# Cross-attention layers on one core: stacked Q and K rows laid six partitions apart, waits by head groups, five shared PSUM banks, a new list schedule

## The chip, the cores and the metric

One core of a Trainium2 chip runs the whole program. The metric is device time in microseconds (us) of one execution; several executions of the same program give a median. The profile is one further execution, recorded by the hardware profiler.

## The reference

Input x has shape (4, 1024, 256): four batches of 1024 tokens. Two layers follow each other; all matrix products are in float32.

```
# layer 0
n1 = layernorm(x);  q, k, v = split(n1 @ qkv_w.T)          # 16 heads of 16
keep = sigmoid(router(block means of k)) > 0.5             # 16 blocks of 64 tokens, from batch 0
s = q k / 16, NEG where a block is not kept, -inf above the diagonal
x = x + softmax(s) v @ sa_out_w.T + b
x = x + cross_attention(layernorm(x), ctx)                 # 16 heads of 16, 77 context rows
x = x + relu(layernorm(x) @ ff_w1.T + b) @ ff_w2.T + b     # 256 -> 1024 -> 256
# layer 1
x = layernorm(cross_attention(x, ctx) + x)                 # 16 heads of 64, 77 context rows
```

## The kernel before, in words

A first part (to about 154 us) multiplies the weights of both cross-attentions with the context and computes which blocks are kept. The main part then runs, for each of the four batches, four kinds of work that overlap between batches:

- **Splitting (names LX, LN1, LT1, QKV, HI, RE, MI, LO, STK).** For each half of a batch (512 tokens) the normalised input is transposed into x1T, and QKV makes four tiles of 128 features by 512 tokens (i = 0 to 3: two of Q, two of K) and four of V. Each Q or K tile is split into three bf16 parts, high, middle and low: HI (ScalarE, L1197) rounds, RE (VectorE, L1327) subtracts, MI (ScalarE, L1200) rounds, LO (VectorE, L1330) subtracts and rounds. STK (SyncE, L965) then copies the parts by DMA into the stacks QS and KS: a tile holds 8 heads, and each of six slots takes one part, 16 rows by 8 heads by 512 tokens, from 128 partitions of the tile into 16 partitions of the stack, so an STK is six DMAs of 128 KB. Two buffers of parts alternate: HI of tile n waits until STK of tile n-2 has landed. All buffers of this step lie in the tile U, which later holds the exponentials of the scores: the first exponentials of a batch wait until every STK of that batch has landed (L1208 to L1212).
- **Self-attention (MAX, MSP, MT, MD, S, VAL, EVO, OT).** A batch has eight groups w: two halves of the queries times four groups g of four heads. MAX (PE L1048, VectorE L1336) computes scores once to find row maxima; MD (L970) brings the maxima by DMA into two rows of QS; S (PE L1066, ScalarE L1213) computes scores with the maximum already subtracted, and takes exponentials; VAL (L1081) multiplies with V. One matmul over 97 or 99 rows of QS and KS sums all six products of parts. Before MAX and S, TensorE waits for all four STK of each half that it reads (`stack_done`, L1041 to L1043 and L1058 to L1060).
- **Tiles of 128 tokens, eight per batch.** Output projection, cross-attention 0 (SC0 scores, EX0 exponentials L1251, NM0, PT0, PV0, CO0), feed-forward, and cross-attention 1 (SC1, EX1 and so on), with normalisations between them; every tile is stored at the end (L973).

**What sets the order.** `program_ops` lists every step with its engine, an assumed duration, an extra latency and what it waits for. `program_orders` is a list scheduler: it repeatedly takes the step that can start first, with a small weight (0.003) on a due time from `group_due`, and writes down one fixed order per engine. On the chip each engine follows its order and waits on semaphores; an instruction that waits holds up everything behind it on its engine. The planner also assigns PSUM banks: bank 7 for VAL, banks 0 and 1 for S, 2 and 3 for the scores SC0 and SC1, and 4 to 6 for all else. A step that takes a bank waits until its last user has been read.

```python
op("sp", "STK", b, hf, i, 1.5, ("dve", "LO", b, hf, i), lat=2.5)       # the plan's price of an STK, L190
...
dst, slots = ((QS, Q_SLOTS), (KS, K_SLOTS))[x]                         # L962
for slot, part in enumerate(slots):
    sp.dma_start(dst[slot * DH:(slot + 1) * DH, t, f * 8:(f + 1) * 8, :],
                 parts[:, n % 2, part, :]).then_inc(stacked[n % 2], 16)
```

Of the kernel before, what the change touches and what calls it, by code (L numbers as in the profile page):

```python
# [31 lines left out]
P = 128  # L32
B, S, D = 4, 1024, 256
# [26 lines left out]
KEEP_ROW = len(Q_SLOTS) * DH  # L60
MAX_ROW = KEEP_ROW + 1

BANKS_OF = {"o": (7,), "st": (0, 1), "sc": (2, 3), "any": (4, 5, 6)}
RING = {n: r for r, names in (("any", "ATT LT1 LT2 LT3 XT4 PT0 PT1 SAO CAQ PV0 CO0 CO1 FF1 FF2 QKV MAX MT OT"),
                              ("st", "S"), ("sc", "SC0 SC1")) for n in names.split()}
PACKED_READER = {"PT0": "PV0", "PT1": "CO1"}


# [33 lines left out]
SLOT_AT = {n: k for k, n in SLOT_OF.items()}  # L102


def at(b, t, n):

    k = b * n + t
    return divmod(k, n) if k >= 0 else None


def program_ops():

    ops = {}
# [8 lines left out]
    def tile(eng, name, b, t, i=0):  # L122

        return (eng, name, b + t // TT, t % TT, i)

    def norm(name, b, t, src, *after):
        op("dve", name, b, t, 0, 1.15 if name != "LN1" else 0.7, tile("dve", "N" + name, b, t - 1), *after)
# [30 lines left out]
    for b in range(B):  # L158
# [17 lines left out]
        for hf in range(2):  # L176
            for i in range(8):
                op("pe", "QKV", b, hf, i, KD * (HALF if i < 4 else D) * F, *[("act", "LT1", b, t, 0) for t in range(4 * hf, 4 * hf + 4)])
                if i >= 4:
                    op("act", "QKV", b, hf, i, 0.35, ("pe", "QKV", b, hf, i))  # L180
                    continue
                n = 8 * b + 4 * hf + i
                two = ((n - 2) // 8, (n - 2) // 4 % 2, (n - 2) % 4)
                eng = "dve" if i < 2 else "act"
                op(eng, "QKV", b, hf, i, 0.7, ("pe", "QKV", b, hf, i), ("dve", "LO", *two))
                op("act", "HI", b, hf, i, 0.6, (eng, "QKV", b, hf, i), ("sp", "STK", *two))
                op("dve", "RE", b, hf, i, 0.74, ("act", "HI", b, hf, i))
                op("act", "MI", b, hf, i, 0.6, ("dve", "RE", b, hf, i))
                op("dve", "LO", b, hf, i, 0.72, ("act", "MI", b, hf, i))
                op("sp", "STK", b, hf, i, 1.5, ("dve", "LO", b, hf, i), lat=2.5)  # L190

        for w in range(NW):
            hf, g = divmod(w, NG)
            n = b * NW + w
            before, two = divmod(n - 1, NW), divmod(n - 2, NW)
            stacked = [("sp", "STK", b, x, i) for x in range(hf + 1) for i in range(4)]
            for m, (pieces, *_) in enumerate(MAX_JOBS[hf]):
                us = sum(p[3] + P * p[5] for p in pieces) / 2400
                op("pe", "MAX", b, w, m, us, *stacked)
                op("dve", "MAX", b, w, m, 0.7 if pieces[0][3] != 3 * P else 0.57, ("pe", "MAX", b, w, m), ("dve", "MSP", *two, 0))  # L200
            op("dve", "MSP", b, w, 0, 0.65, *each("dve", "MAX", b, w, len(MAX_JOBS[hf])), ("pe", "MT", *two, 0))
            op("pe", "MT", b, w, 0, 0.06, ("dve", "MSP", b, w, 0))
            op("act", "MT", b, w, 0, 0.27, ("pe", "MT", b, w, 0), ("sp", "MD", *two, 0))
            op("sp", "MD", b, w, 0, 0.35, ("act", "MT", b, w, 0), lat=2.2)
            for s, units in enumerate(SLOTS[hf]):
                k = SLOT_OF[b, w, s]
                begun = [("pe", "QKV", b, 1, 7), ("sp", "STK", b, 1, 2), ("sp", "STK", b, 1, 3)] if (w, s) in ((0, 0), (0, 1)) else []
                for u, pieces in enumerate(units):
                    us = sum(HALF - p[2] + P * p[4] if len(units) == 4 else 2 * P + P for p in pieces) / 2400
                    i = 4 * s + u  # L210
                    op("pe", "S", b, w, i, us, ("sp", "MD", b, w, 0), *stacked)
                    op("act", "S", b, w, i, 0.54, ("pe", "S", b, w, i), *([("pe", "VAL", *SLOT_AT[k - 2])] if k >= 2 else []), *begun)
                op("pe", "VAL", b, w, s, (HALF if len(units) == 4 else 2 * P) * F + 0.22,
                   *[("act", "S", b, w, 4 * s + u) for u in range(len(units))], ("act", "QKV", b, hf, 7))
            op("act", "EVO", b, w, 0, 0.55, ("pe", "VAL", b, w, len(SLOTS[hf]) - 1), ("pe", "OT", *before, 0), ("dve", "NLN1", b, 7, 0))
            op("pe", "OT", b, w, 0, 0.45, ("act", "EVO", b, w, 0))
            op("dve", "OT", b, w, 0, 0.8, ("pe", "OT", b, w, 0),
               *[("pe", "FF1", b - 1, 2 * hf + x, i) for x in range(2) for i in range(4)])
# [23 lines left out]
    return {k: (us, lat, [a for a in after if a in ops]) for k, (us, lat, after) in ops.items()}  # L242


PERIOD, FIRST, STRETCH, EAGER = 345.0, 95.0, 2.0, 0.003


def group_due(name, b, t, i):

    begin = FIRST + PERIOD * b  # L250
    if name in ("MAX", "MSP", "MT", "MD", "S", "VAL", "EVO", "OT"):
        ahead = 60.0 if name in ("MAX", "MSP", "MT", "MD") else 0.0
        return (begin + 37.5 * (t - NG) if t >= NG else begin - PERIOD + 235.0 + 27.5 * t) - ahead
    if name in ("LX", "LN1", "NLN1", "LT1"):
        return begin - PERIOD + 160.0 + 20.0 * (t // 4)
    if name in ("QKV", "HI", "RE", "MI", "LO", "STK"):
        return begin - PERIOD + 175.0 + 20.0 * t
    if name in ("LK0", "LV0", "LA1", "LVW", "LC"):
        return begin - 60.0
    return begin + PERIOD / TT * (2 * t + 1 if name == "FF1" else t)  # L260


def program_orders():
# [390 lines left out]
def layers(nc, a, scr, out):  # L654
    ctx = ExitStack()
    with ctx:
# [267 lines left out]
        with nc.Block(no_gpsimd_drain=True) as block:  # L924
            @block.sync
            def _(sp):
# [4 lines left out]
                for name, b, t, i in orders["sp"]:  # L931
# [16 lines left out]
                    elif name == "LVW":  # L948
                        after(sp, "pe", "CO1", b - 1, TT - 1)
                        sp.dma_start(VW1[:].rearrange("p c n -> p (c n)"), scr["VW1"][b, :, :]).then_inc(got[name], 16)  # L950
                    elif name == "LC":
                        until(sp, 16 * (TT * b if t else TT * b - 4), y_stored)
                        sp.dma_start(cur[:, 4 * t:4 * t + 4, :], a["x"][b, t * HALF:(t + 1) * HALF, :].rearrange("(t p) d -> p t d", p=P)).then_inc(got_cur[t], 16)
                    elif name == "LX":
                        after(sp, "pe", "OT", b - 1, NW - 1)
                        if t >= 2:
                            after(sp, "dve", "NLN1", b, t - 2)
                        sp.dma_start(xin[:, t % 2, :], a["x"][b, t * P:(t + 1) * P, :]).then_inc(got_x[t % 2], 16)
                    elif name == "STK":

                        x, f = i // 2, i % 2
                        dst, slots = ((QS, Q_SLOTS), (KS, K_SLOTS))[x]  # L962
                        after(sp, "dve", "LO", b, t, i)
                        for slot, part in enumerate(slots):
                            sp.dma_start(dst[slot * DH:(slot + 1) * DH, t, f * 8:(f + 1) * 8, :],  # L965
                                         parts[:, n % 2, part, :]).then_inc(stacked[n % 2], 16)
                    elif name == "MD":
                        hf, g = divmod(t, NG)
                        after(sp, "act", "MT", b, t)
                        sp.dma_start(QS[MAX_ROW:MAX_ROW + 2, hf, g * G:(g + 1) * G, :].rearrange("s h n -> s (h n)"), mrow[:, t % 2, :]).then_inc(got_max[t % 2], 16)  # L970
                    elif name == "STORE":
                        after(sp, "pool", "FIN", b, t)
                        sp.dma_start(out[b, t * P:(t + 1) * P, :], cur[:, t, :]).then_inc(y_stored, 16)  # L973
# [39 lines left out]
            def _(pe):  # L1013
# [11 lines left out]
                for name, b, t, i in orders["pe"]:  # L1025
# [5 lines left out]
                    elif name == "QKV":  # L1031
# [1 line left out]
                            after(pe, "act", "LT1", b, 4 * t + u)  # L1033
                        o = take(pe, name, b, t, i)
                        if i < 4:
                            product(o[:], signal, [(wqkv[:, kk, i * P:(i + 1) * P], x1T[:, kk, :]) for kk in range(KD)])
                        else:
                            product(o[:, 0:D], signal, [(x1T[:, kk, (i - 4) * P:(i - 3) * P], wqkv[:, kk, 2 * D:]) for kk in range(KD)])
                    elif name == "MAX":
                        hf, g = divmod(t, NG)  # L1040
                        for x in range(hf + 1):  # L1041
                            for y in range(4):
                                stack_done(pe, b, x, y)  # L1043
                        until(pe, 64, keep_ready)
                        o = take(pe, name, b, t, i)
                        for hd, y, k0, n, c, diag in MAX_JOBS[hf][i][0]:
# [9 lines left out]
                    elif name == "S":  # L1056
                        hf, g = divmod(t, NG)
                        for x in range(hf + 1):  # L1058
                            for y in range(4):
                                stack_done(pe, b, x, y)  # L1060
                        max_row_done(pe, b, t)
                        o = take(pe, name, b, t, i)
                        units = SLOTS[hf][i // 4]
# [100 lines left out]
            def _(act):  # L1164
# [12 lines left out]
                for name, b, t, i in orders["act"]:  # L1177
# [13 lines left out]
                    elif name == "QKV":  # L1191
                        act.activation(V[:, 4 * t + i - 4, :, 0:DH], have(act, name, b, t, i)[:, 0:D].rearrange("p (h d) -> p h d", h=H), ACT.Copy).then_inc(signal, 1)
                    elif name == "HI":
                        after(act, "dve" if i < 2 else "act", "QKV", b, t, i)
                        if n >= 2:
                            stack_done(act, (n - 2) // 8, (n - 2) // 4 % 2, (n - 2) % 4)
                        act.activation(parts[:, n % 2, 0, :], qk[:, n % 2, :], ACT.Copy).then_inc(signal, 1)  # L1197
# [239 lines left out]
```

## Time and profile before

| | |
|---|---|
| time, median of 3 runs | 1830.3 us (1825.84 to 1830.6) |
| time of the profiled execution | 1828.05 us |
| its span in the profile | 1826.4 us |
| mean granted TensorE clock | 0.944 of full speed |
| TensorE matmul busy | 1628.3 us, 89% of the span |
| VectorE, ScalarE busy | 937.8 us (51%), 944.8 us (52%) |
| GpSimd busy | 392.3 us (21%) |

The profile gives times in us unless marked ns. PE is TensorE (PEld its weight loads), DVE VectorE, ACT ScalarE, POOL GpSimd, SPq the queue of SyncE that issues DMAs. L965 is line 965 of the kernel. Matmuls are pipelined, so a busy PE is not a PE at its peak. PEclk is the granted TensorE clock as a share of full speed (1.00 is 2.4 GHz, 0.50 is 1.2 GHz). "a <- b" after an idle time names what ended it.

### The profile page before, as it was taken

How to read it: one execution, taken by the hardware profiler on the slowest of the kernel's cores; microseconds unless marked ns; L12 is line 12 of the kernel's file. 1: busy time of each engine (PE TensorE's matmuls, PEld its weight loads, DVE VectorE, ACT ScalarE, POOL GpSimd, SP SyncE). 2: the span in 40 equal slices, each digit the busy share in tenths (PEclk: the TensorE clock that was granted, in tenths of full speed). 3: DMA queues.
4: the chain of work that ended last, by engine and by line, in shares of the span. 5: the costliest groups of instructions: out<-in, count | busy, mean ns of one | idle time of the engine just before them, and what ended most of it. 6: DMA issues, size and time to landing. Idle time of an engine off the chain costs nothing.

```text
span 1826.4 us, 27127 instructions
## 1 busy us (share of the span) xinstructions
PE 1628.3 (89%) x9754; PEld 1111.5 (61%) x9754; DVE 937.8 (51%) x1974; ACT 944.8 (52%) x2632; POOL 392.3 (21%) x565
## 2 busy tenths in 40 slices
PE   7765689999689999998679999997789999999996
PEld 5553344577457656666457566765556565778875
DVE  3553468625455675435345765444555666334432
ACT  3542146766345555655236655755345566555542
POOL 2012000224112112233012211332011221224322
PEclk9886789999889999999889999998899999999998
DMA  6355620002560010104530000026410000010000
GB/s 207 149 232 136 77 28 2 1 1 44 55 74 15 4 34 4 64 26 61 59 36 4 29 20 4 19 75 76 57 21 5 19 27 4 4 69 16 4 6 9
DMA packets 52081, 81.28 MB, mean 45 GB/s; under 512 B 8579, under 2 KB 45560, under 8 KB 49136
## 3 DMA queue, kind: packets, MB, share of 16 engines
q1 hardware_dynamic: 51952, 79.60, 20.5%
q8 instruction: 76, 1.25, 0.3%
q14 instruction: 53, 0.43, 0.1%
HBM read 33.53 MB, written 20.55 MB: 30 GB/s over the span
## 4 chain that ended last, share of the span: by engine, by line
PE 68%; DMA 7%; SPq 5%; DVE 5%; ACT 4%; issue 2%; POOL 0%; DVEq 0%; ACTq 0%
PE bank L1022 28%; PE bank L1081 8%; PE bank L1066 7%; PE bank L1048 6%; PE bank L1155 5%; SPq L965 5%; PE bank L1138 4%; PE bank L1128 3%; DMA QS<-U 3%; DMA KS<-U 3%; DVE mxp L1336 2%; PE bank L1111 2%; PE bank L1017 2%; PE bank L1069 2%; ACT prob L1251 1%
## 5 line engine op out<-in xcount | busy, mean ns | idle before, releaser
L1213 ACT ACTIVATE U<-bank 128x512 f32<-128x512 f32 x576 | 324.9, 605 | 178.8 <-PE bank L1069 69.4
L1336 DVE TENSOR_REDUCE mxp<-bank 128x1 f32<-128x512 f32 (+3 forms) x608 | 364.8, 654 | 101.8 <-PE bank L1050 81.5
L1251 ACT ACTIVATE prob<-bank,neg 128x77 f32<-128x77 f32 x1024 | 248.0, 339 | 120.3 <-DVE neg L1364 117.8
L1004 POOL TENSOR_TENSOR prob<-prob,rec 128x616 f32<-128x616 f32 x128 | 156.2, 1222 | 598.7 <-DVE rec L1374 598.0
L1048 PE MATMUL bank<-KS,QS 97*128 97x512 bf16 (+3 forms) x768 | 228.1, 349 | 44.3 <-DMA KS<-U 24.4
L1066 PE MATMUL bank<-QS,KS 99*128 99x512 bf16 (+3 forms) x768 | 218.5, 333 | 30.4 <-ACT U L1213 18.9
L1301 DVE TENSOR_TENSOR cur<-bank,cur 128x256 f32<-128x256 f32 x128 | 54.1, 423 | 309.9 <-PE bank L1022 309.6
L1364 DVE TENSOR_REDUCE neg<-bank 128x4 f32<-128x308 f32 x256 | 120.0, 471 | 143.7 <-PE bank L1022 141.2
L1048 PEld LDWEIGHTS bank<-KS,QS 97*128 97x128 bf16 x768 | 75.1, 102 | 164.9 <-DVE mxp L1336 86.0
L1022 PE MATMUL bank<-A,x4T 128*128 128x308 f32 x512 | 160.0, 438 | 2.5 <-ACT prob L1251 2.5
L987 POOL TENSOR_SCALAR norms<-norms 128x1 f32<-128x1 f32 x120 | 27.7, 231 | 603.6 <-DVE norms L1285 602.8
L1081 PE MATMUL bank<-U,V 128*17 128x512 f32 (+3 forms) x1536 | 154.8, 491 | 0.0
L1022 PE MATMUL bank<-VW,probT 128*128 128x256 f32 x640 | 147.2, 386 | 0.6 <-ACT probT L1259 0.6
L1066 PEld LDWEIGHTS bank<-QS,KS 99*128 99x128 bf16 x768 | 74.9, 99 | 114.5 <-ACT U L1213 61.9
L1259 ACT COPY probT<-bank 128x512 f32<-128x512 f32 (+1 forms) x192 | 95.4, 524 | 94.2 <-PE bank L1128 93.6
L1022 PEld LDWEIGHTS bank<-VW,probT 128*128 128x128 f32 x640 | 121.8, 193 | 21.2 <-issue 2.6
L1155 PE MATMUL bank<-attn,wf 128*128 128x256 f32 x512 | 121.9, 393 | 14.1 <-ACT U L1168 7.8
L1373 DVE TENSOR_REDUCE sum<-prob 128x8 f32<-128x616 f32 x128 | 101.2, 791 | 59.3 <-ACT prob L1251 58.8
L1155 PEld LDWEIGHTS bank<-attn,wf 128*128 128x128 f32 x512 | 100.0, 198 | 32.2 <-ACT U L1168 8.2
L1022 PE MATMUL bank<-wf,hid 128*128 128x256 f32 x512 | 118.7, 386 | 0.6 <-ACT hid L1265 0.5
L1022 PEld LDWEIGHTS bank<-A,x4T 128*128 128x128 f32 x512 | 92.3, 196 | 35.0 <-issue 10.1
L1022 PEld LDWEIGHTS bank<-wf,hid 128*128 128x128 f32 x512 | 96.9, 193 | 17.2 <-ACT hid L1265 1.7
(165 smaller groups left out, 2421.7 us busy)
## 6 DMA issues: line engine op xcount, KB each, us to landing
QS<-U SPq DMA_DIRECT2D x96, 128.0 KB, 6.2
KS<-U SPq DMA_DIRECT2D x96, 128.0 KB, 5.8
scr_VW<-c_VW SPq DMA_DIRECT2D x4, 1280.0 KB
VW<-scr_VW SPq DMA_DIRECT2D x4, 1280.0 KB, 5.9
scr_A<-c_A SPq DMA_DIRECT2D x4, 1232.0 KB
A<-scr_A SPq DMA_DIRECT2D x4, 1232.0 KB
out_y<-cur SPq DMA_DIRECT2D x32, 128.0 KB, 1.7
U<-in_x SPq DMA_DIRECT2D x24, 128.0 KB, 2.0
```

What stands on the lines that cost most here:

```text
L1004: pool.tensor_tensor(x, x, rec16[:, k, i * half:(i + 1) * half].unsqueeze(2).broadcast_to([P, half, M]), ALU.mult).then_inc(signal, 1)
L1022: last = pe.matmul(o, l, r, start=i == 0, stop=i == len(pairs) - 1)
L1048: last = pe.matmul(o[:, c:c + n], QS[0:MAX_ROW, hf, h, q:q + P], KS[0:MAX_ROW, k0 // HALF, h, 0:n], start=True, stop=not diag)
L1066: last = pe.matmul(o[:, c:c + n], KS[0:MAX_ROW + 2, j // 4, h, j % 4 * P:(j % 4 + 1) * P], QS[0:MAX_ROW + 2, hf, h, n0:HALF], start=True, ...
L1081: last = pe.matmul(o[32 * hd:32 * hd + VC, n0:HALF], V[:, j, g * G + hd, :], probs[:, k % 2, u, c:c + HALF - n0], start=i == 0, stop=i == ...
L1155: last = pe.matmul(o[:, f % 2 * 2 * P:(f % 2 + 1) * 2 * P], wf1[:, kk, f * P:(f + 1) * P], x3T[:, 2 * t:2 * t + 2, kk * P:(kk + 1) * P], s ...
L1213: act.activation(probs[:, k % 2, i % 4, :], have(act, name, b, t, i)[:], ACT.Exp).then_inc(signal, 1)
L1251: last = act.activation(prob[k][:, h * M:(h + 1) * M], o[:, r * M:(r + 1) * M], ACT.Exp, bias=neg16[:, k, h:h + 1])
L1259: act.copy(probT[:, c0:c1, :].rearrange("p c n -> p (c n)"), have(act, name, b, t, i)[:, 0:(c1 - c0) * P]).then_inc(signal, 1)
L1336: dve.reduce_max(mxp[:, t % 2, part, hd:hd + per, y], o[:, 0:per * w].rearrange("p (h n) -> p h n", h=per), AX.X).then_inc(signal, 1)
L1364: dve.tensor_reduce(neg16[:, int(name[2]), 4 * i:4 * i + 4], o[:, 0:BC].rearrange("p (h m) -> p h m", m=M), AX.X, ALU.max, negate=True).th ...
L1373: step(dve.reduce_sum(sum16[:, k, lo:lo + half], x, AX.X))
```

## The change

Six edits, of which the first sets where data lies and the others set waits, banks and the order:

1. The 16 rows of slot s go to partitions s, s + 6, s + 12, ... s + 90 of QS and KS instead of 16 s to 16 s + 15. Rows 0 to 95 are filled as before, and QS and KS in the same manner.
2. QKV's four tiles come in the order Q0, K0, Q1, K1 instead of Q0, Q1, K0, K1: even tiles are drained by VectorE, odd ones by ScalarE.
3. MAX and S wait for the two STK that hold the heads of their group, not for all four of each half.
4. SC0 and SC1 lose their own two banks; banks 2 to 6 are shared by all but S and VAL.
5. The plan prices an STK at 3.9 us of SyncE and 2.2 us of latency (it was 1.5 and 2.5), and plans MAX with the new waits.
6. `group_due` has new numbers.

```diff
-BANKS_OF = {"o": (7,), "st": (0, 1), "sc": (2, 3), "any": (4, 5, 6)}
+BANKS_OF = {"o": (7,), "st": (0, 1), "any": (2, 3, 4, 5, 6)}
...
-                eng = "dve" if i < 2 else "act"
+                eng = "act" if i % 2 else "dve"
...
-                op("sp", "STK", b, hf, i, 1.5, ("dve", "LO", b, hf, i), lat=2.5)
+                op("sp", "STK", b, hf, i, 3.9, ("dve", "LO", b, hf, i), *overwritten(b, hf, i), lat=2.2)
...
-            stacked = [("sp", "STK", b, x, i) for x in range(hf + 1) for i in range(4)]
+            stacked = [("sp", "STK", b, x, i) for x in range(hf + 1) for i in (g // 2 * 2, g // 2 * 2 + 1)]
...
-PERIOD, FIRST, STRETCH, EAGER = 345.0, 95.0, 2.0, 0.003
+PERIOD, FIRST, STRETCH, EAGER = 379.9067, 83.6077, 2.0, 0.003
+SELF_HALF, SELF_FIRST, SELF_STEP, MAX_AHEAD = 30.4166, 273.9245, 26.5733, 60.0
+PRE_NORM, PRE_SPLIT, PRE_HALF, FF_PLACE = 160.0, 181.7041, 21.4723, 1.0
...
-        return (begin + 37.5 * (t - NG) if t >= NG else begin - PERIOD + 235.0 + 27.5 * t) - ahead
+        return (begin + SELF_HALF * (t - NG) if t >= NG else begin - PERIOD + SELF_FIRST + SELF_STEP * t) - ahead
...
-        return begin - PERIOD + 175.0 + 20.0 * t
+        return begin - PERIOD + PRE_SPLIT + PRE_HALF * t
...
-                        x, f = i // 2, i % 2
+                        f, x = divmod(i, 2)
...
-                            sp.dma_start(dst[slot * DH:(slot + 1) * DH, t, f * 8:(f + 1) * 8, :],
+                            sp.dma_start(dst[slot:len(slots) * DH:len(slots), t, f * 8:(f + 1) * 8, :],
...
-                            product(o[:], signal, [(wqkv[:, kk, i * P:(i + 1) * P], x1T[:, kk, :]) for kk in range(KD)])
+                            product(o[:], signal, [(wqkv[:, kk, (i % 2 * 2 + i // 2) * P:(i % 2 * 2 + i // 2 + 1) * P], x1T[:, kk, :]) for kk in range(KD)])
...
-                            for y in range(4):
-                                stack_done(pe, b, x, y)
+                            for y in range(2):
+                                stack_done(pe, b, x, g // 2 * 2 + y)
```

The last of these edits stands at MAX and again at S. `overwritten` returns an empty list. The function `at`, which nothing calls, is removed.

## Rows read from the trace of the kernel before

**Rows 1.** Stretches: length, busy PE, PEld, DVE, ACT, POOL (x count), PEclk, DMA share, GB/s.
```profile
157.00:241.00 84.00, 48.81 (x186) 25.85 (x186) 33.23 (x58) 18.26 (x40) 2.18 (x4) 0.72 0.75 125
241.00:330.00 89.00, 87.20 (x692) 42.90 (x693) 67.61 (x133) 60.05 (x125) 5.40 (x8) 0.98 0.01 2
...
456.00:546.00 90.00, 70.67 (x358) 47.85 (x360) 43.45 (x87) 34.28 (x94) 11.03 (x14) 0.87 0.58 66
546.00:848.00 302.00, 296.09 (x1915) 200.69 (x1908) 170.13 (x368) 181.88 (x508) 79.37 (x116) 1.00 0.08 25
848.00:948.00 100.00, 68.09 (x339) 46.04 (x338) 41.36 (x83) 33.40 (x91) 9.80 (x14) 0.81 0.55 62
...
1254.00:1344.00 90.00, 65.57 (x338) 43.45 (x336) 40.20 (x84) 31.95 (x79) 11.31 (x18) 0.85 0.57 67
...
1656.00:1702.00 46.00, 45.24 (x251) 37.66 (x250) 23.66 (x54) 25.28 (x89) 17.61 (x25) 1.00 0.01 4
```

**Rows 2.** The page's chain that ended last, shares of the span by engine and line.
```profile
PE 68%; DMA 7%; SPq 5%; DVE 5%; ACT 4%; issue 2%; POOL 0%; DVEq 0%; ACTq 0%
PE bank L1022 28%; PE bank L1081 8%; PE bank L1066 7%; PE bank L1048 6%; PE bank L1155 5%; SPq L965 5%; PE bank L1138 4%; PE bank L1128 3%; DMA QS<-U 3%; DMA KS<-U 3%; DVE mxp L1336 2%; PE bank L1111 2%; PE bank L1017 2%; PE bank L1069 2%; ACT prob L1251 1%
```

**Rows 3.** Waits over the span: waiter <- releaser: us in total, times, longest us.
```profile
ACT U L1197 <- DMA QS<-U: 75.3, 15, 7.9
ACT U L1213 <- DMA KS<-U: 38.7, 3, 14.4
PE bank L1048 <- DMA KS<-U: 24.4, 4, 9.2
SPq L970 <- ACT mrow L1203: 545.9, 27, 41.3
```

**Rows 4.** SyncE in order of time: start us, us, what, how many (first two, then batch 1).
```profile
165.11 7.86 SPq L965 DMA_DIRECT2D QS<-U  x12
183.07 7.68 SPq L965 DMA_DIRECT2D KS<-U  x12
...
449.79 7.74 SPq L965 DMA_DIRECT2D QS<-U  x12
...
520.00 8.95 SPq L965 DMA_DIRECT2D KS<-U  x12
```

**Rows 5.** Line 965: duration of one issue in ns; time to landing.
```profile
L965 SPq DMA_DIRECT2D QS<-U x96: 546/606/663, 165.1 to 1305.8; - x96
...
DMA to landing us min/median/max: 3.3/6.1/8.8
```

**Rows 6.** DMA issues: what, how many, KB each, median us from issue to landing.
```profile
QS<-U SPq DMA_DIRECT2D x96, 128.0 KB, 6.2
...
U<-in_x SPq DMA_DIRECT2D x24, 128.0 KB, 2.0
...
QS<-prob SPq DMA_DIRECT2D x2, 16.0 KB, 2.2
```

**Rows 7.** ScalarE in batch 0, in order of time, with its idle time before.
```profile
161.95 0.63 ACT L1197 ACTIVATE U<-U 128x512 bf16<-128x512 f32 x1 [4.66 <-DVE U L1323]
...
177.29 0.63 ACT L1197 ACTIVATE U<-U 128x512 bf16<-128x512 f32 x1 [7.95 <-DMA QS<-U]
...
240.83 1.08 ACT L1213 ACTIVATE U<-bank 128x512 f32<-128x512 f32 x2 [14.39 <-DMA KS<-U]
```

**Rows 8.** VectorE (first LO) and TensorE (first MAX) in batch 0.
```profile
164.40 0.68 DVE L1330 TENSOR_TENSOR U<-U 128x512 bf16<-128x512 f32 x1
...
198.67 0.26 PE L1048 MATMUL bank<-KS,QS 97*128 97x128 bf16 x1 [7.57 <-DMA KS<-U]
```

**Rows 9.** Line 1066 (S matmuls): duration min/median/max ns, first and last start us, forms.
```profile
L1066 PE MATMUL bank<-QS,KS x768: 218/377/635, 234.5 to 1608.3; 99*128 99x512 bf16 x96, 99*128 99x384 bf16 x64, 99*128 99x256 bf16 x32
```

**Rows 10.** Waits at the cross-attention scores, over the span.
```profile
ACT prob L1251 <- DVE neg L1364: 117.8, 99, 7.6
...
PE bank L1022 <- ACT prob L1251: 4.2, 12, 0.8
```

More of the change, by code:

```diff
@@ L61 @@
 MAX_ROW = KEEP_ROW + 1
-BANKS_OF = {"o": (7,), "st": (0, 1), "sc": (2, 3), "any": (4, 5, 6)}
-RING = {n: r for r, names in (("any", "ATT LT1 LT2 LT3 XT4 PT0 PT1 SAO CAQ PV0 CO0 CO1 FF1 FF2 QKV MAX MT OT"),
-                              ("st", "S"), ("sc", "SC0 SC1")) for n in names.split()}
+BANKS_OF = {"o": (7,), "st": (0, 1), "any": (2, 3, 4, 5, 6)}
+RING = {n: r for r, names in (("any", "ATT LT1 LT2 LT3 XT4 PT0 PT1 SAO CAQ PV0 CO0 CO1 FF1 FF2 QKV MAX MT OT SC0 SC1"),
+                              ("st", "S")) for n in names.split()}
 PACKED_READER = {"PT0": "PV0", "PT1": "CO1"}
@@ L102 @@
 SLOT_AT = {n: k for k, n in SLOT_OF.items()}
-def at(b, t, n):
-    k = b * n + t
-    return divmod(k, n) if k >= 0 else None
 def program_ops():
@@ L124, in tile, with overwritten @@
         return (eng, name, b + t // TT, t % TT, i)
+    def overwritten(b, hf, i):
+        return []
     def norm(name, b, t, src, *after):
@@ L251, in group_due @@
     if name in ("MAX", "MSP", "MT", "MD", "S", "VAL", "EVO", "OT"):
-        ahead = 60.0 if name in ("MAX", "MSP", "MT", "MD") else 0.0
-        return (begin + 37.5 * (t - NG) if t >= NG else begin - PERIOD + 235.0 + 27.5 * t) - ahead
+        ahead = MAX_AHEAD if name in ("MAX", "MSP", "MT", "MD") else 0.0
+        return (begin + SELF_HALF * (t - NG) if t >= NG else begin - PERIOD + SELF_FIRST + SELF_STEP * t) - ahead
     if name in ("LX", "LN1", "NLN1", "LT1"):
-        return begin - PERIOD + 160.0 + 20.0 * (t // 4)
+        return begin - PERIOD + PRE_NORM + PRE_HALF * (t // 4)
     if name in ("QKV", "HI", "RE", "MI", "LO", "STK"):
-        return begin - PERIOD + 175.0 + 20.0 * t
+        return begin - PERIOD + PRE_SPLIT + PRE_HALF * t
     if name in ("LK0", "LV0", "LA1", "LVW", "LC"):
         return begin - 60.0
-    return begin + PERIOD / TT * (2 * t + 1 if name == "FF1" else t)
+    return begin + PERIOD / TT * (2 * t + FF_PLACE if name == "FF1" else t)
 def program_orders():
@@ L1058, in _ @@
                         for x in range(hf + 1):
-                            for y in range(4):
-                                stack_done(pe, b, x, y)
+                            for y in range(2):
+                                stack_done(pe, b, x, g // 2 * 2 + y)
                         max_row_done(pe, b, t)
@@ L1193, in _ @@
                     elif name == "HI":
-                        after(act, "dve" if i < 2 else "act", "QKV", b, t, i)
+                        after(act, "act" if i % 2 else "dve", "QKV", b, t, i)
                         if n >= 2:
```

## The prediction

> **What bounds the kernel now.** I read the stretches first [rows 1], cut where DMA traffic is high. Two kinds alternate. In the plain stretches, as 546 to 848 and 1656 to 1702, TensorE is busy 98% of the time at a granted clock of 1.00: there it is the bound, and nothing but fewer matmuls would help. In the stretches in which a batch is split and stacked, TensorE is busy 58% (157 to 241), 79%, 68% and 73% of the time, and its clock is granted at 0.72 to 0.87, between its levels of 1.2 and 2.4 GHz. Busy time by clock gives the work done at full speed: 70.7 x 0.87 = 61.5 of 90 us, 68.1 x 0.81 = 55.2 of 100, 65.6 x 0.85 = 55.7 of 90. So batches 1 to 3 lose 28.5 + 44.8 + 34.3 = 108 us there, while the plain stretch of 302 us loses 6. The 84 us of batch 0 hold 35 us of work.
>
> The chain that ended last says who is to blame [rows 2]: besides TensorE's 68%, the issues of line 965 hold 5% and their transfers to QS and KS 3% each, 11% of 1826 us or 200 us. The waits say how it acts [rows 3]: ScalarE's HI stands 75 us for stacks to land, its first exponentials 39 us, TensorE's MAX 24 us. The first is the worst, since ScalarE works in a fixed order and the exponentials and drains of other tiles queue behind HI. SyncE itself has slack: it waits 546 us for row maxima alone.
>
> Then one round in detail. An STK is six issues of 0.606 us [rows 5], 3.7 us; two STK are issued in a row from 165.1, and the next two from 183.1, 18.0 us later [rows 4]. The first STK's issue ends at 165.1 + 3.9 = 169.0, and the HI that needs it starts at 177.3 [rows 7]: 8.3 us to landing. The first transfer of a burst takes 3.3 us, the slowest 8.8 [rows 5]. Growth of 5.5 us over the 11 later transfers of a burst means that one takes 0.5 us more than its issue, 1.1 us for 128 KB: about 119 GB/s. The same 128 KB from DRAM into all 128 partitions lands after 2.0 us [rows 6].
>
> **Part 1, rows six apart.** The transfer keeps its size and its count of pieces; its 16 rows of 8 KB now lie all over partitions 0 to 95 instead of in 16 neighbours. No row shows such a layout. Bounds: not better than the 2.0 us of a transfer into 128 partitions, not worse than today's 8.3 us; the narrow destination is what differs from the 2.0 us row of equal size, so I take 2.4 us, near that row. A round is then 3.7 us of issue, 2.4 to land, and HI, RE, MI, LO, which takes 165.1 - 161.95 = 3.1 us from the first HI to the end of LO [rows 7, 8], with 0.5 for hops: 9.7 us instead of 17.5 to 18. SyncE's two STK of a round are 7.4 us, less than that, so its queue doesn't set the round.
>
> The Trainium skill (SBUF — State Buffer, section "Door 1: The DMA port swizzle") says that a DMA goes as fast as the number of the 16 ports its partitions reach, that four neighbours share a port with the four 32 further on, and it gives 104 GB/s for partitions 0 to 15, four ports. This trace agrees, with 119 GB/s for 16 neighbours. By that rule rows 0, 6, ... 90 reach 13 ports, at most two rows on one, so a transfer would take half as long, an estimate of about 0.55 us, below its issue. The same section also speaks against hoping for more: partitions 0 to 63 gain only 4% over 0 to 31.
>
> **Batch 0.** From the first issue at 165.1 to the first exponential at 240.8 [rows 4, 7] are 75.7 us. The new ladder: three rounds of 9.7, the last pair's 7.4, 2.4 to land and 0.5, together 39.4, so the exponentials may begin 36 us earlier. But the row maxima bind next: VectorE is busy 67.6 of the following 89 us [rows 1]. MAX now starts at 198.7 after the second round [rows 8]; with the waits by groups it can start when the first round has landed, about 165.1 + 7.4 + 2.4 + 1 = 176, 22 us earlier. So batch 0 gains between 22 and 36 us; I take 30.
>
> **Batches 1 to 3.** The ladder of batch 1 runs from 449.8 to 520.0 + 9.0 + 8.3 = 537, 87 us. The new one takes 39 us, and I add 8 because the second half's QKV waits for x1T: 47. If a stretch keeps its loss per us of ladder, (87 - 47) / 87 = 46% of the loss goes. If the plan fills the new ladder with tiles of the batch before, so that TensorE does 95% of full-speed work, the stretches shrink to (61.5 + 55.2 + 55.7) / 0.95 = 181 of 280 us: 98 us gained. So 45 to 98 us. I take 75, above the middle, because cross-attention tiles alone, from 1656 on, when the last S matmul lies 48 us back [rows 1, 9], keep TensorE at 98%: the filling exists, if HI no longer blocks ScalarE.
>
> **The other edits.** Tiles in the order Q0, K0, Q1, K1: the same four drains; each STK still issues six DMAs, only K0 goes past Q1 on SyncE; VectorE and ScalarE at half load hide it, and without that cover it would cost a drain (0.6 us) a round. Waits by groups: counted in batch 0; later batches have them inside the 75. Groups 2 and 3 still wait for the last STK, and so do the first exponentials. Maxima behind an STK on SyncE's queue wait at most two STK, as now. Shared banks: today TensorE waits 4.2 us in all, at most 0.8 at a time, for a score bank [rows 10]; that much could be gained, and if each of the 64 score groups (32 tiles, two attentions) paid the longest of them it would cost 51 us. I take 0, since the row is near it. The plan's price of an STK rises from 4.0 to 6.1 us; what it is worth is in the 75. Due times weigh 0.003, so 100 us of them outweigh only 0.3 us of start: moves are local. GpSimd, at 21%, gets nothing new in its queue.
>
> **Sum.** 30 + 75 = 105 us from the profiled 1828.05 (span 1826.4 and 1.65 around it): 1723. The median stands 2.25 above that execution, so 1725. The forecast's own ends: 1830 - 22 - 45 = 1763 and 1830 - 36 - 98 - 4 = 1692.
>
> **Rivals.**
> *The transfers stay slow.* Every engine of the DMA may still be writing 8 KB into one partition, and if that, not the neighbourhood, costs 1.1 us, rows six apart change nothing. Against it: 16 KB of the keep row into one single partition landed after 2.2 us [rows 6]; with 1.1 us per 8 KB it could hardly. For it: no row shows spread rows. Then only the waits by groups (some 10 us in batch 0) and a plan that is 6 us short per STK instead of 8 (perhaps 5 us a batch) remain: 1805, between 1795 and 1835. Chance 0.12.
> *Fast transfers, but the stretches stay empty.* Tiles of the older batch are chains of steps; if the order leaves too few of them beside the ladder, only part of the 45 comes and TensorE waits elsewhere, for MAX results or the second half's QKV: 1763 to 1795. Chance 0.12.
> *All stretches fill and the end of the program shortens too:* under 1692. Chance 0.06.
> *Slower: the shared banks clog.* A score bank is held until its maximum and four exponentials are done. Today that can hold up only the two score banks; shared, four of five banks can be held, and MAX, transposes and feed-forward queue behind on TensorE. The exponentials wait 117.8 / 99 = 1.2 us for the maxima [rows 10], up to 7.6. The point at which it eats the gain is 105 / 64 = 1.6 us per score group. At 2.2 us each it costs 141: 1866. Against it: the two banks alone cost 4.2 us now. Chance 0.05.
>
> **Numbers.** The forecast has 0.65. About 0.3%, 5.5 us, is what a measurement of this kernel tells from no change. Slow transfers put 0.03 within that and 0.09 faster, so faster 0.92, same 0.03, slower 0.05. Range: the forecast's 1692 to 1763 (0.65), the empty stretches to 1795 (0.12), and a little of the others: 1690 to 1795.
>
> **What would show it.** Landing of the stacks near 2.4 us instead of 6.2, rounds of some 10 us on SyncE, HI's wait for QS from 75 us to under 15, MAX's wait for KS gone, first exponential of batch 0 near 205, and granted clock near 1.00 in the later split stretches. Landing still near 6 would prove part 1 wrong; fast landing with TensorE still under 80% in those stretches, the 75; a score-bank wait over 50 us, the banks.

## The result and the profile after

The changed kernel takes 1659.94 us (median; 1659.21 to 1665.91) against 1828.27: ratio 0.9087, 95% interval 0.906 to 0.9113. That is 168 us less, where 105 were forecast, and below the range's lower end of 1690. The profiled execution took 1665.91 us (span 1664.2) and is the slowest of the four.

The transfers first; the page's DMA issues of the changed kernel, columns as in [rows 6]:

```profile
QS<-U SPq DMA_DIRECT2D x96, 128.0 KB, 2.4
KS<-U SPq DMA_DIRECT2D x96, 128.0 KB, 2.4
```

Landing is 2.4 us in the median against 6.2, as taken. What waits for it, from ScalarE's waits over the span, columns as in [rows 3]:

```profile
ACT U L1197 <- DMA QS<-U: 10.6, 5, 3.8
ACT U L1197 <- DMA KS<-U: 5.6, 5, 1.8
ACT U L1213 <- DMA KS<-U: 3.8, 1, 3.8
```

HI's 75 us on QS are 11, the exponentials' 39 us are 4, and MAX no longer waits for KS at all. Batch 0 on ScalarE, in order of time, beside [rows 7]:

```profile
164.34 0.63 ACT L1197 ACTIVATE U<-U 128x512 bf16<-128x512 f32 x1 [4.66 <-DVE U L1323]
...
211.28 1.73 ACT L1213 ACTIVATE U<-bank 128x512 f32<-128x512 f32 x3 [3.75 <-DMA KS<-U]
```

The first HI starts 2.4 us later than before (the first part took longer in this execution), the first exponentials 29.6 us earlier: batch 0 gains 32 us, against 30 forecast. Now the stretches of the changed kernel, cut around the same splits as [rows 1], columns as there:

```profile
159.40:211.30 51.90, 42.69 (x186) 23.32 (x186) 31.40 (x57) 17.88 (x40) 2.16 (x4) 0.85 0.72 202
...
409.00:466.00 57.00, 56.32 (x285) 41.31 (x284) 33.60 (x67) 31.77 (x93) 10.71 (x15) 1.00 0.43 116
466.00:773.00 307.00, 304.20 (x2027) 208.41 (x2026) 182.58 (x393) 187.60 (x521) 80.48 (x117) 1.00 0.07 24
773.00:833.00 60.00, 58.96 (x303) 42.66 (x302) 39.50 (x81) 32.38 (x90) 12.38 (x18) 1.00 0.40 110
...
1130.00:1190.00 60.00, 59.88 (x339) 45.34 (x338) 39.74 (x85) 34.21 (x95) 13.52 (x21) 1.00 0.41 113
...
1586.00:1664.20 78.20, 62.63 (x274) 49.22 (x272) 22.23 (x53) 25.48 (x86) 20.44 (x28) 0.91 0.03 9
```

Where TensorE did 68%, 55% and 62% of full-speed work in the three split stretches of 90 to 100 us, it now does 98 to 100% in 57 to 60 us, at a granted clock of 1.00. Length less busy time by clock gives 2 us lost there, against 108. The end of the program still loses some 21 us.

### The profile page after: what moved, and what is told of

The parts are those of the page before. It is cut to its first block and busy times, and to the rows that moved or that the text cites. A ratio compares the mean times of both kernels' runs of the same rounds, so it can differ in the third digit from the quotient of the medians.

```text
span 1664.2 us, 27021 instructions
## 1 busy us (share of the span) xinstructions
PE 1577.6 (95%) x9754; PEld 1097.3 (66%) x9754; DVE 939.4 (56%) x1974; ACT 942.7 (57%) x2632; POOL 392.6 (24%) x565
## 5 line engine op out<-in xcount | busy, mean ns | idle before, releaser
L1336 DVE TENSOR_REDUCE mxp<-bank 128x1 f32<-128x512 f32 (+3 forms) x608 | 359.1, 654 | 52.0 <-PE bank L1050 30.0
L1251 ACT ACTIVATE prob<-bank,neg 128x77 f32<-128x77 f32 x1024 | 244.3, 349 | 84.0 <-DVE neg L1364 83.3
L1048 PE MATMUL bank<-KS,QS 97*128 97x512 bf16 (+3 forms) x768 | 204.8, 330 | 5.7 <-DVE mxp L1336 4.2
L1022 PE MATMUL bank<-A,x4T 128*128 128x308 f32 x512 | 153.5, 427 | 0.0
L1155 PE MATMUL bank<-attn,wf 128*128 128x256 f32 x512 | 117.4, 383 | 1.0 <-ACT attn L1168 0.9
L1155 PEld LDWEIGHTS bank<-attn,wf 128*128 128x128 f32 x512 | 95.1, 190 | 17.8 <-issue 2.8
```

Source lines behind the costliest of these rows:

```text
L1022: last = pe.matmul(o, l, r, start=i == 0, stop=i == len(pairs) - 1)
L1048: last = pe.matmul(o[:, c:c + n], QS[0:MAX_ROW, hf, h, q:q + P], KS[0:MAX_ROW, k0 // HALF, h, 0:n], start=True, stop=not diag)
L1155: last = pe.matmul(o[:, f % 2 * 2 * P:(f % 2 + 1) * 2 * P], wf1[:, kk, f * P:(f + 1) * P], x3T[:, 2 * t:2 * t + 2, kk * P:(kk + 1) * P], s ...
L1251: last = act.activation(prob[k][:, h * M:(h + 1) * M], o[:, r * M:(r + 1) * M], ACT.Exp, bias=neg16[:, k, h:h + 1])
L1336: dve.reduce_max(mxp[:, t % 2, part, hd:hd + per, y], o[:, 0:per * w].rearrange("p (h n) -> p h n", h=per), AX.X).then_inc(signal, 1)
```

## The experiments

Each kernel differs from the one before (B) or the changed one (C) by the edit shown; medians are to be held against 1828 to 1832 for B (run beside each) and 1660 for C. Brackets give the ratio to B and its 95% interval.

**Transfers or plan.** `rows_only` is B with edit 1; `old_rows` is C without it.

```diff
-sp.dma_start(dst[slot * DH:(slot + 1) * DH, t, ...
+sp.dma_start(dst[slot:len(slots) * DH:len(slots), t, ...
```

> The kernel before with the rows six apart and nothing else. Theory A (the shorter transfer alone carries the gain, since nothing holds ScalarE up any more): most of the 168 us, so 1690 to 1720. Theory B (the plan carries it: transfers shorten the ladder, but an order made for other prices leaves the split stretches partly empty): batch 0's 30 us and the 46% of the stretches, 1730 to 1765. Both: landing near 2.4 us.

> The changed kernel with the rows of a slot back in 16 neighbouring partitions; order, banks and waits stay new. Theory A: nearly all is lost, 1780 to 1830, HI waits 60 us or more. Theory B: the new order hides much of the slow transfers, 1700 to 1760. Both: landing near 6 us.

Measured: rows_only 1749.85 us (0.9556, 0.9539 to 0.9572), old_rows 1708.84 (0.9337, 0.9322 to 0.9353). The rows alone bring 81 us; everything but the rows brings 122, with transfers nearly as slow as ever. Both times lie in theory B's ranges; of theory A only one sign came, HI's waits of over 60 us in old_rows. Line 965 and ScalarE's waits in old_rows:

```profile
DMA to landing us min/median/max: 2.9/5.6/8.7
```

```profile
ACT U L1197 <- DMA KS<-U: 34.6, 10, 5.1
ACT U L1197 <- DMA QS<-U: 30.4, 9, 7.6
```

HI still waits 65 us there (82 in B), and yet the kernel is 122 us faster than before: HI's wait was a sign of the loss, not its measure.

**How spread.** `rows_two` is C with the rows two apart inside 32 partitions; its order of instructions is C's.

```diff
-dst[slot:len(slots) * DH:len(slots), t, ...
+dst[slot // 2 * 32 + slot % 2:slot // 2 * 32 + 32:2, t, ...
```

> The changed kernel with the 16 rows of a slot two partitions apart inside 32 partitions (slots in pairs), instead of six apart. If landing depends on how many rows share a group of partitions that lie on one port, by the port rule of the SBUF page two rows on each of eight ports: landing 2.4 to 2.7 us and 1655 to 1668. If it is the width of 96 partitions that matters: landing 3.5 to 5 us and 1670 to 1700.

Measured: 1664.09 us (0.9098, 0.9078 to 0.9117). Line 965:

```profile
DMA to landing us min/median/max: 2.4/2.6/5.1
```

Landing 2.6 us: 32 partitions do nearly as well as 96, 16 neighbours do not. By the port rule of the Trainium skill (SBUF — State Buffer, "Door 1: The DMA port swizzle") both layouts have at most two rows on a port, and 16 neighbours four; these three layouts agree with it. They agree as well with a rule that goes by the distance between the rows; no run tells the two apart.

**The plan's inputs, undone one by one in C.** `old_price`: 1.5 and 2.5 us for an STK. `wait_all`: MAX and S behind all four STK. `old_tiles`: Q0, Q1, K0, K1. `old_due`: the old due times. `own_banks`: two banks of their own for the scores.

```diff
-BANKS_OF = {"o": (7,), "st": (0, 1), "any": (2, 3, 4, 5, 6)}
+BANKS_OF = {"o": (7,), "st": (0, 1), "sc": (2, 3), "any": (4, 5, 6)}
```

> The changed kernel with the plan's old price of an STK (1.5 and 2.5 us) instead of 3.9 and 2.2, which only changes the order. Theory A: within 10 us of 1660. Theory B: each of the 32 STK is 2 us later than planned and what was planned behind it stands still, 1680 to 1720.

> The changed kernel with the old waits, MAX and S of a group behind all four STK of a half, in the plan as in the kernel. By the prediction: MAX of batch 0 starts a round later, about 10 us later, so 8 to 22 us in batch 0, and in the later batches little, since other tiles fill: 1668 to 1685. If the order alone decides: anything within 15 us of 1660, with the loss not in batch 0.

> The changed kernel with the tiles in the order Q0, Q1, K0, K1 again, waits still by head groups (so a group waits for tile 0 or 1 and tile 2 or 3). By the prediction the drains cost nothing, but the first groups now wait for the second round: as with the old waits, 1665 to 1685.

> The changed kernel with the old numbers of the due times, which only changes the order. If the due times matter little, as their weight of 0.003 suggests: 1652 to 1670. If their placing of the split earlier in the period of the batch before is what fills the stretches: 1690 to 1740, with TensorE under 90% busy in them.

> The changed kernel with two banks of their own for the cross-attention scores again, three for the rest. By the prediction (the shared banks are worth nothing, as TensorE waited only 4 us for a score bank before): within 6 us of 1660. If the plan uses the freedom to start other work during the splits: 1675 to 1700, the loss in the split stretches.

| undone in C | us | ratio to B (95%) | costs |
|---|---|---|---|
| STK price | 1685.63 | 0.9201 (0.9186 to 0.9216) | 26 |
| waits by groups | 1670.46 | 0.913 (0.9107 to 0.9152) | 11 |
| tile order | 1666.06 | 0.9112 (0.9091 to 0.9133) | 6 |
| due times | 1708.24 | 0.9326 (0.9311 to 0.9342) | 48 |
| shared banks | 1732.8 | 0.9474 (0.945 to 0.9497) | 73 |

The waits and the price cost what was expected, at the lower ends. The loss of wait_all is in batch 0, as was said: MAX starts 23.8 us after the first issue of a stack instead of 15.7, and from there to the first stack of batch 1 are 245.4 us instead of 241.4, while the other batches differ by less than 0.5. (The two profiled executions differ by 4 us, the medians by 11.) The tile order's 6 us are not clear of noise, as C's own four runs lie 6.7 us apart. The last two went against what the prediction said of them. old_due lies in the second of its ranges, but TensorE is busy 94 to 96% in its later splits, not under 90%; own_banks lies beyond both of its ranges. Where own_banks loses: a middle batch, from its first STK to the first of the next, in C and then in own_banks (columns as in [rows 1]).

```profile
409.30:773.20 363.90, 360.43 (x2310) 249.79 (x2309) 216.09 (x459) 219.27 (x613) 91.19 (x132) 1.00 0.13 38
```

```profile
411.40:795.00 383.60, 372.01 (x2319) 251.69 (x2318) 219.61 (x468) 220.66 (x614) 96.11 (x139) 1.00 0.12 36
```

The next batch takes 373.3 us instead of 357.2. So the two lose 20 and 16 us, 8 and 10 of it idle time, the rest busy time at the same clock. The stretches don't hold quite the same work: counted by kind of matmul, own_banks has some 5 us more of it in the first and 1 in the second. The whole runs do hold the same 9754 matmuls, at a mean granted clock of 0.974 in both, and there TensorE's busy time is 26 us longer (the pages of C and own_banks):

```profile
PE 1577.6 (95%) x9754; PEld 1097.3 (66%) x9754; DVE 939.4 (56%) x1974; ACT 942.7 (57%) x2632; POOL 392.6 (24%) x565
PE 1603.9 (93%) x9754; PEld 1094.7 (63%) x9754; DVE 942.7 (55%) x1974; ACT 945.6 (55%) x2632; POOL 394.2 (23%) x565
```

The line that grows most is MAX. In C and then in own_banks: count, then busy us and mean ns of one, then idle us before it and what ended that.

```profile
L1048 PE MATMUL bank<-KS,QS 97*128 97x512 bf16 (+3 forms) x768 | 204.8, 330 | 5.7 <-DVE mxp L1336 4.2 <-ACT U L1190 0.3
L1048 PE MATMUL bank<-KS,QS 97*128 97x512 bf16 (+3 forms) x768 | 215.3, 332 | 12.8 <-DVE mxp L1336 10.7 <-DVE norms L1285 0.3 <-ACT probT L1259 0.2
```

One matmul takes nearly as long in both, and all of them, added up one by one, take 3485 and 3488 us. So they overlap less in own_banks, as far as their modelled ends tell: small gaps hide in the busy time. MAX has 11 us more busy and 7 us more idle time. TensorE's waits for a score bank show little of the 73 us: 3.8 us in own_banks, as in B [rows 10], and 0.4 in C.

```profile
PE bank L1022 <- ACT prob L1251: 3.8, 9, 1.4
```

But another bank shows more. Before MAX, the weight loads (PEld) wait for VectorE to read the maxima (mxp), which frees a bank of the group that MAX takes its own from. That group has three banks in B and own_banks, and five in C. In B, C and own_banks:

```profile
PEld bank L1048 <- DVE mxp L1336: 86.0, 170, 1.1
PEld bank L1048 <- DVE mxp L1336: 42.5, 80, 2.7
PEld bank L1048 <- DVE mxp L1336: 83.4, 161, 2.0
```

So the edit gives MAX, the transposes and the feed-forward two banks more, and MAX uses them. These waits are not the measure of the gain either: weight loads run beside matmuls, and B with the shared banks alone (banks_only, below) waits 54.1 us here, 32 less than B, but is only 10 us faster. That the plan puts other work, or nothing, where a step would have to wait for a bank may be the rest; no run shows it.

**Banks and due times by themselves.** `banks_only`: B with edit 4. `due_only`: B with edit 6. `own_banks_old_due`: C without 4 and 6. `rows_banks`: B with 1 and 4.

> The kernel before with the five shared banks and nothing else. Theory of the banks (few banks for scores lengthen every tile's chain and leave TensorE without work, whatever the rest of the plan): 1750 to 1795. Theory of the fit (the new due times suit five banks only, which is why taking the banks away cost 73 us): within 15 us of 1828.

> The kernel before with the new numbers of the due times and nothing else. Theory of the banks: some gain, 1790 to 1820, as the split comes earlier beside the older batch. Theory of the fit: with two score banks the new numbers are no better or worse than the old ones, 1820 to 1850.

> The changed kernel with two banks of their own for the scores and the old due times. Theory of the banks: worse than either undone alone, 1745 to 1780. Theory of the fit: better than with own banks and the new due times, 1700 to 1728.

> The kernel before with the rows six apart and the shared banks, old plan prices, waits, tile order and due times. Rows alone gave 1750. Theory of the banks: 40 us or more on top, 1680 to 1715. Theory of the fit: 1735 to 1765.

Measured: 1818.66 (0.995, 0.9932 to 0.9968), 1799.91 (0.9851, 0.9829 to 0.9873), 1732.69 (0.9476, 0.9452 to 0.95) and 1730.87 (0.9473, 0.9450 to 0.9496). Neither theory holds in all four: banks_only lies in the range of the fit, due_only in that of the banks, the other two in none. The banks bring 10 us to B, 19 to rows_only (1749.85), 24 to own_banks_old_due (to old_due's 1708.24), and 73 with the new due times. The due times bring 28 us to B, 48 with five banks, and 0 with own banks (1732.69 against 1732.8). The gains do not add up: each depends on the other edits.

**Is C a lucky point?** `near_due_a` is C with period 384 and start 85; `near_due_b` with 31, 276 and 27 for self-attention; `mid_due` with all due numbers halfway to the old; `old_self` with self-attention's old ones (37.5, 235, 27.5); `own_banks_near` is near_due_a with own banks.

```diff
-PERIOD, FIRST, STRETCH, EAGER = 379.9067, 83.6077, 2.0, 0.003
+PERIOD, FIRST, STRETCH, EAGER = 384.0, 85.0, 2.0, 0.003
```

> The changed kernel with the period of the due times at 384 instead of 379.9 and their start at 85 instead of 83.6, about 1%. If the due times act by where they place the split and the groups (a smooth effect): 1655 to 1668. If the list schedule is sensitive, so that the numbers in the change are one good point among many: 1672 to 1715.

> The changed kernel with the due times of self-attention moved by 1 to 2% (31, 276 and 27 instead of 30.4, 273.9 and 26.6). Smooth effect: 1655 to 1668. Sensitive schedule: 1672 to 1715.

> The changed kernel with all due numbers halfway between the old ones (1708 us) and the new ones (1660). Smooth effect: 1675 to 1695. Sensitive schedule: as far off as any other point, 1690 to 1720.

> The changed kernel with the old due times of self-attention alone (37.5, 235 and 27.5), period and splitting new. If self-attention's place is what the old numbers had wrong: near old_due's 1708, 1695 to 1715. If it is just another point of a sensitive schedule: 1672 to 1692.

> near_due_a (1677 us) with two banks of their own for the scores. If the shared banks are worth some 50 us at any due times near the new ones: 1722 to 1740. If the 73 us were the luck of one good point against one bad point: 1690 to 1710.

Measured: 1676.67 (0.916, 0.9143 to 0.9177), 1678.12 (0.9171, 0.9156 to 0.9186), 1688.58 (0.9223, 0.9208 to 0.9239), 1723.46 (0.9432, 0.9408 to 0.9456) and 1731.54 (0.9469, 0.9449 to 0.9489). A move of 1 or 2% costs 17 to 18 us, so by these two neighbours some 17 us of C are one good point of a sensitive schedule, which no reason in the change explains: as far as a forecast goes, luck. Under that lies a slope: mid_due is about halfway to old_due, as the smooth reading had it. old_self fits neither range: with only self-attention's numbers old it is worse than with all of them old, so the numbers act together. With own banks three sets of due times give 1731.5 to 1732.8: there the due times make no difference. At the same due times (near_due_a), the banks are worth 55 us.

**Slow transfers, priced right.** `old_rows_priced` is old_rows with 8.3 us of latency in the plan instead of 2.2.

> The changed kernel with the rows back in 16 neighbours, and the plan told the latency they then have, 8.3 us instead of 2.2. With the wrong price it took 1709. If the loss there is only that the plan believes in a short latency: 1665 to 1685, the same as with spread rows but for batch 0. If the transfers' length itself costs, because too little work is at hand beside the ladder: 1700 to 1720.

Measured: 1699.08 us (0.9285, 0.927 to 0.9301), 10 less than with the wrong price, just under the second range and outside both. HI's waits for stacks fall to 9.8 and 0.8 us, but 39 us of old_rows' 49 stay: the length of the transfers costs by itself, also when the plan knows it. Part of this may be the sensitivity above.

## Why the prediction was wrong

- **What bounds the kernel:** half right. The split stretches were rightly blamed: of their 108 us, 106 are gone. But TensorE, 98% busy in the plain stretches, was taken for the bound there, so that "nothing but fewer matmuls would help". C has the same 9754 matmuls; the two profiled spans differ by 162 us, 32 of them in batch 0 and 106 in the later splits, and the 24 that remain lie outside both. own_banks, too, loses over whole batches.
- **Part 1:** landing 2.4 us was taken and is the median. The first round missed. The rounds of batch 0 begin at 167.8, 182.4, 191.3 and 201.5, so 14.6, 8.9 and 10.1 us against 9.7:

```profile
167.84 3.91 SPq L965 DMA_DIRECT2D QS<-U  x6
...
182.42 3.79 SPq L965 DMA_DIRECT2D QS<-U  x6
```

The first twelve transfers landed later than all others, while the DMA queues moved 302 GB/s (159.4 to 177.7); that this traffic held them up is likely, but not tested. Their line, from 167.0 to 176.5:

```profile
DMA to landing us min/median/max: 4.6/4.9/6.5
```

- **Batch 0,** 30 us: 32 measured, between bounds of 22 and 36. MAX starts 15.7 us after the first issue, not 11, and the first exponentials 43.4 us after it, not 39.4. The waits by groups, "some 10 us", cost 11 when undone.
- **Batches 1 to 3:** the lower bound has a slip: 46% of the 108 us is 50, not 45. With 30 for batch 0 it gives 75 to 80, and rows_only gave 81, but in part by luck. There the first exponentials come 56 us after the first issue (76 in B, 43 in C), so batch 0 gains 20, not 30, and the later ladders, from the first issue to the last landing, take 63 to 69 us (85 to 92 in B), not 47. In C they take 50 to 58, also longer than 47, and yet nothing is lost beside them: the loss does not go by the length of the ladder. The full sum of 105 counted every edit but the banks and the due times; that kernel, own_banks_old_due, gains 96 (1828.4 to 1732.7).
- **The step that failed:** "Shared banks ... I take 0, since the row is near it", and with it "moves are local" for the due times. Together these two edits are worth 73 us (1732.7 to 1659.9), of which the banks alone are 24, the due times alone 0, and the rest comes only with both; some 17 belong to this one point of the due times. The row taken for the price shows how long TensorE waits for a score bank; the waits of MAX's weight loads, 86 us in B, were not read. The weight of 0.003 was read as small, but a step chosen otherwise can change all that follow, and 1 or 2% of the due numbers moved the time by 17 us.
- **The ceiling of 98 us:** it took 95% of full-speed work as the best a split stretch can do, and gave the plain stretches nothing. C does 98 to 100% in the first. That the banks alone cause this is not shown. The Trainium skill (Perfetto Trace Analysis, section "Optimization Strategy") says that consistent bubbles on the engine that should be saturated can mean too little PSUM for the next tile. The 161 waits of MAX's weight loads in own_banks, 0.5 us each, agree with it, though TensorE's matmuls read 97% busy in the batch shown.
- **The rivals:** the transfers did not stay slow, and the price of that rival, 1805, was off by 96 us, since old_rows, with slow transfers, takes 1709. The shared banks did not clog: TensorE waits 0.4 us at line 1022 for exponentials (4.2 before).

Left open: how the 73 us of banks and due times arise, as no run shares the banks with the scores alone or with MAX and the other steps alone; and whether the due times of the change are the best for five banks.

## What to carry to other kernels

Where a list scheduler writes the order, no one wait row prices a scarce resource: here the score banks' row read 4 us, and other users of the banks were never looked at. Look at the waits of all who share it, and price it by planning with more of it and running that. Edits to such a plan do not add, so measure them together as well as alone, and try neighbours of a tuned number before believing what it is worth. A DMA into few partitions is worth spreading: the same 128 KB landed after 2.4 us instead of 6.2 with nothing else changed.

## What was not expected of the hardware

Rows two apart inside 32 partitions land after 2.6 us, nearly as soon as six apart over 96 (2.4), where 16 neighbours took 6.2. And TensorE's busy time differs by 26 us for the same 9754 matmuls at the same mean clock of 0.974 (1603.9 in own_banks, 1577.6 in C), so a stretch that reads 97 or 98% busy may have room that the reading doesn't show.
